# Writing out TensorE's loop over the pairs of a decoder layer, and exchanging two value products

### What is the reference?

```python
def _mha(s, t, kv_w, q_w, o_w, o_b, mask):
    k, v = jnp.split(s @ kv_w, 2, axis=-1)
    q = t @ q_w
    k, v, q = (_heads(k), _heads(v), _heads(q))
    scores = jnp.einsum('bhqd,bhkd->bhqk', q, k) * D ** (-0.5)
    scores = jnp.where(mask[:, None] == 0, -1000000000.0, scores)
    attn = jax.nn.softmax(scores, axis=-1)
    o = jnp.einsum('bhqk,bhkd->bhqd', attn, v)
    return o.transpose(0, 2, 1, 3).reshape(...) @ o_w + o_b

def step(t, p):                      # scanned over the 6 layers
    tn = _ln(t, norm_g, norm_b)
    t = _mha(tn, tn, skv, sq, sow, sob, tgt_mask) + t
    tn = _ln(t, norm_g, norm_b)
    t = _mha(src, tn, ckv, cq, cow, cob, src_mask) + t
    tn = _ln(t, pg, pb)
    return t + (jax.nn.relu(tn @ w1 + b1) @ w2 + b2)
```

### What was edited?

TensorE's loop over pairs becomes a Python loop, so that four copies of its body stand one behind the other inside the loop over layers. The index of the iteration is still computed from the layer's register, and the layer of the next pair now follows from `p` when the program is built. The loops of the other engines stay as they are. Value products 1 and 2 change places in TensorE's order.

```diff
             with pe.Fori(0, L) as l:
-                with pe.Fori(0, PAIRS) as p:
+                for p in range(PAIRS):
                     it = l * PAIRS + p
-                    next_layer = (it + 1) // PAIRS
+                    next_layer = l + (p + 1) // PAIRS
                     at = Place(MAIN_LOOP, it)
...
                     weights("w_o")
                     out_rows(at, [oT[:, c, :] for c in range(HC)], [w_o[:, c, :] for c in range(HC)], slots=OUT_SLOTS)
-                    values(at, (1, 2))
+                    values(at, (2, 1))
 
 
                     normed(at, 0, "sum0")
```

### Where does the old version spend its time?

One profiled execution on the slowest core, in us unless ns is written; L12 is line 12 of the kernel. 1 busy time (PEld: TensorE's weight loads), 2 busy tenths in 40 slices (PEclk: granted clock), 3 DMA queues, 4 the chain that ended last, 5 costly groups with the idle time before them and its releaser, 6 DMA issues.

```text
span 3157.7 us, 72157 instructions
## 1 busy us (share of the span) xinstructions
PE 2910.2 (92%) x23656; PEld 2337.1 (74%) x23656; DVE 1678.7 (53%) x6361; ACT 1300.5 (41%) x4274; POOL 963.0 (30%) x1169
## 2 busy tenths in 40 slices
PE   6675899999999999999999999999999999999999
PEld 4454778778778768778778778778778778777777
DVE  2342546546546546546546546546546546545555
ACT  2222335335335335335335335335344434444444
POOL 0000324324324324324324323323323323323323
PEclk9887899999999999999999999999999999999999
DMA  4002011031111021111022111022111022111010
GB/s 151 26 0 81 1 27 27 2 83 42 55 27 27 2 83 47 50 27 27 2 83 58 39 27 27 2 83 65 32 27 27 2 83 66 31 27 27 2 27 13
DMA packets 132313, 121.56 MB, mean 38 GB/s; under 512 B 15261, under 2 KB 121318, under 8 KB 130278
## 3 DMA queue, kind: packets, MB, share of 16 engines
q1 hardware_dynamic: 131942, 116.53, 14.4%
HBM read 115.59 MB, written 0.92 MB: 37 GB/s over the span
## 4 chain that ended last, share of the span: by engine, by line
issue 51%; POOL 24%; PE 20%; DVE 2%; ACT 1%; POOLq 1%; DMA 0%; SPq 0%; DVEq 0%; ACTq 0%
POOL prob L541 17%; PE proj L581 8%; PE proj L601 3%; POOL prob L511 3%; PE sum L601 3%; PE sum L769 2%; POOL ctx_parts L532 1%; PE proj L573 1%; POOL tw L491 1%; PE score L745 1%; PE tr L756 1%; PE sum L581 1%; DVE qcT L1191 1%; POOLq L540 1%; POOL ctx_parts L529 1%
## 5 line engine op out<-in xcount | busy, mean ns | idle before, releaser
L541 POOL TENSOR_TENSOR prob<-prob,rtotal 128x375 f32<-128x375 f32 x672 | 543.4, 812 | 750.0 <-DVE rtotal L1451 749.0
L961 ACT ACTIVATE prob<-prob,negmax 128x375 f32<-128x375 f32 (+1 forms) x688 | 418.8, 609 | 452.3 <-DVE negmax L1442 421.6
L884 PE MATMUL sum<-pT,ctx 32*128 32x224 f32 (+1 forms) x4608 | 500.6, 358 | 12.6 <-DVE qcT L1434 12.6
L884 PE MATMUL tr<-pT,ctx 32*128 32x224 f32 (+1 forms) x4608 | 500.6, 358 | 0.0
L884 PEld LDWEIGHTS sum<-pT,ctx 32*128 32x128 f32 (+1 forms) x4608 | 417.7, 185 | 73.2 <-issue 53.7
L1442 DVE CUSTOM_DVE_ANT_0 prob<-score,cbias 128x375 f32<-128x375 f32 x672 | 358.3, 533 | 193.5 <-PE score L581 192.1
L884 PEld LDWEIGHTS tr<-pT,ctx 32*128 32x128 f32 (+1 forms) x4608 | 417.0, 185 | 0.0
L581 PE MATMUL score<-ctx_parts,qc_high 128*128 128x376 f32 x1344 | 412.5, 388 | 0.0
L1460 DVE STREAM_TRANSPOSE pT<-prob 128x384 f32<-128x384 f32 x672 | 373.9, 560 | 0.0
L511 POOL TENSOR_TENSOR prob<-prob,rtotal 112x448 f32<-112x448 f32 x200 | 186.4, 932 | 575.8 <-DVE rtotal L1318 575.8
L1032 ACT ACTIVATE prob<-prob,negmax 112x112 f32<-112x112 f32 x800 | 298.9, 377 | 86.3 <-DVE negmax L1336 86.2
(11 more groups left out here) (170 smaller groups left out, 5009.6 us busy)
## 6 DMA issues: line engine op xcount, KB each, us to landing
ctx<-ctx SPq DMA_DIRECT2D x192, 176.0 KB
w_kv<-sa_kv SPq DMA_DIRECT2D x6, 2048.0 KB, 10.0
f<-ff_w SPq DMA_DIRECT2D x12, 1024.0 KB, 9.5
cmask<-ctx_mask SPq DMA_DIRECT2D x24, 375.0 KB, 4.5
w_q<-sa_q SPq DMA_DIRECT2D x6, 1024.0 KB, 11.0
w_o<-sa_ow SPq DMA_DIRECT2D x6, 1024.0 KB, 6.5
c_q<-ca_q SPq DMA_DIRECT2D x6, 1024.0 KB, 7.8
c_o<-ca_ow SPq DMA_DIRECT2D x6, 1024.0 KB, 10.4
```

Source lines behind the costliest of these rows:

```text
L541: pool.tensor_tensor(row, row, rtotal[:, G * SG + i:G * SG + i + 1].broadcast_to([P, S2]), ALU.mult).then_inc(prob_ready, 1)
L884: ins = pe.matmul(bank[:, 0:HT * R], ctx4[keys_of, m // (HALVES // NB), j, :], pT[keys_of, m % 2, :, j * R:(j + 1) * R], start=j == 0, sto ...
L961: act.activation(o, i, ACT.Exp, bias=negmax[0:rows, col:col + 1], scale=scale, accum_out=total[0:rows, col:col + 1]).then_inc(exp_ready, 1)
```

### How long did it take before?

| what | value |
|---|---|
| time, median of 3 | 3152.71 us |
| profiled execution | 3159.5 us, its span 3157.7 us |
| mean granted clock of TensorE | 0.963 of full speed |
| TensorE matmuls busy (PE) | 2910.2 us, 92% |
| TensorE weight loads busy (PEld) | 2337.1 us, 74% |
| VectorE busy (DVE) | 1678.7 us, 53% |
| ScalarE busy (ACT) | 1300.5 us, 41% |
| GpSimd busy (POOL) | 963.0 us, 30% |

### What happened to the run time?

Faster: a run takes 2.4% less time than it did.

The changed kernel takes 3076.5 us, the median of 4 runs (3073.19 to 3079.88), beside 3152.53 us for the kernel before. The ratio is 0.9763, 95% interval 0.9752 to 0.9775: 76 us faster.

What follows compares the result with a forecast made beforehand. The prediction took TensorE as the decoder's bound: 3153 us, less 108 us for 18 turns, plus 32 us for the exchange, gave 3077 us. It forecast 3075 us, 8 times in 10 between 3040 and 3108 us.

Steps and rivals of the forecast that it cites:

- the turn of TensorE's pair loop: At the pair loop's jump back in the decoder: 6.0 us each, 18 of 23 go when written out, 108 us saved.
- 2.75 us of slower matmuls: Behind each turn, at a lowered clock: the value product loses 1.75 us, the 16 output matmuls 1.0 us.
- The strongest way to a slower time: In the longer body: supplying instructions causes the 3.3 us, so nothing is saved; about 3185 us; slower had 0.05.
- The exchange: Value products swapped: copy, normalisation and transposes move back 1.85 us, less 0.52 us: 1.33 us, 24 times, 32 us slower.
- The mis-sized term: Ahead of TensorE's transposes: the proj1 product coming second moves them back by one product, 1.85 us.
- the case that only its price was left: Written-out loop saves nothing because the waits reappear in the longer body; the exchange alone gives about 3185 us.
- The milder fear: Ahead of TensorE's transposes: the longer wait lowers the clock too; no size or separate chance given.

### Why was the prediction right, and where its terms were off?

My sum gave 3077 us, I forecast 3075 us without a reason for the difference, and 3076.5 us was measured. The main cause is the turn of TensorE's pair loop, on an engine that is the bound: with the loop written out alone the kernel took 3048.07 us where the kernel before, timed beside it, took 3150.57: 102.5 us for 18 turns, 5.7 us each.

- **A turn costs its standstill and a low clock behind it.** I had put it at 3.27 us of waiting and 2.75 us of slower matmuls, 6.0 us, 108 us in all. The waits ahead of the first value product fell from 75.2 us in 23 to 16.5 us in 5 with the loop written out alone, 58.7 us for 18 turns. That leaves 43.8 of the 102.5 us, 2.4 us a turn, to the clock. My 2.75 us were read from one of the dearest turns: its first value product took 3.73 us, where the 23 turns of that execution took from 2.99 to 3.73 us. The split was tested without any jump: a plain wait of 4.07 us at each of the 18 places where the turns had been cost 120.6 us, 73.2 us in the waits themselves and 2.6 us behind each. The Trainium skill, "TensorE: Matmul & The Clock Gate", Part 1, says that the array's clock is gated by how busy TensorE has lately been. The runs agree: the granted clock was 0.50 behind the plain wait too, and in the changed kernel it was 1.00 wherever pairs met without a turn.
- **The longer body brings no new stalls of the kind.** The strongest way to a slower time was that 3.3 us comes from supplying so many instructions, so that a body four times as long has such waits inside it. None showed: five waits of about 3 us stayed, at the turns of the layer loop, and no other wait of TensorE's matmuls on "issue" inside the decoder's loop reached 0.8 us, before or after. Each turn that went took two 16 KB packets of instructions with it (243 to 207). I take most of the 3.3 us as the time to fetch the head of the body again. The times of the packets in the trace bear this out: at each of the 23 turns of the kernel before one packet starts 0.07 to 0.39 us after TensorE's last matmul, and the next one only about when TensorE starts again or later; at the 18 plain waits there is none. How much of the 3.3 us is the fetch and how much the branch, no run separates.
- **The exchange costs, through VectorE's order.** VectorE copies the product in proj1 before it normalises the rows that TensorE's next transposes need, and the exchange puts that product second. This held: with the copy moved behind the normalisation the kernel took 3047.05 us and the price was gone. It was set too high, at 1.33 us an iteration and 32 us. The transposes come 0.94 us later, and an iteration inside a layer takes 112.82 us where it takes 111.94 without the exchange: 0.88 us, 21 us in 24 iterations. The two kernels with the loop written out differ by 28.4 us in time and 25.0 us in profiled span. Of the 25.0, 4.1 lie ahead of the decoder's loop, in code that both share; nearly all of the 3.4 us beyond them comes from the choice of execution, since the profiled one of the changed kernel was the fastest of its four (3073.19 us). The mis-sized term is the product, taken as half of 3.69 us, a length that holds the modelled end of the last matmul. The weight loads of a product follow each other every 0.43 us, so one product of four is 1.71 us. TensorE also gained 0.68 us and not 0.52 by not waiting, since its product begins 0.20 us before the addition where it began 0.48 us after it. That makes 1.03 us; the last 0.1 us is probably the first weight load, which the wait had laid bare (0.53 us to the next load and not 0.43).
- **The two misses partly cancel.** By the measured times the turns were put 5.5 us too high and the exchange about 4 us too high; by the iterations the exchange was 11 us too high, and the changed kernel's time holds a few microseconds that the exchange doesn't explain. That the sum came within 1 us is partly luck.
- **The price of the exchange doesn't simply add.** I gave about 3185 us for the case that only its price was left. With the loop kept and the products exchanged the kernel took 3161.89 us, 9 to 11 us slower than before and not 32. The waits came as read (21.9 us more), but 10.6 us came back inside the decoder's loop, where behind 5 of 23 turns the clock did not fall in the profiled execution; that the clock accounts for the whole of it is argued and not tested. The milder fear, that the longer wait ahead of the transposes (1.43 us in each iteration) lowers the clock, didn't come true: in the decoder's loop of the changed kernel the granted clock falls at the five turns that stayed and at the very end, and nowhere else.

### What carries over to other kernels?

On the engine that is the bound, count the loop's turns in the waits ("issue", as often as there are jumps) and read the granted clock of the stretch behind one; a turn cost both, here 3.3 us and some 2.4 us, and writing out the inner loop took them away. On another engine the same turns can be free, as VectorE's 2.44 us were here. Before two pieces of work change places on one engine, look at the order in which the engine that takes them works: an early start that moves the piece the other side waits for is a loss, here 0.88 us an iteration on balance, though a wait of 0.52 us went.

### What was not expected of the hardware?

A standstill of over 3 us did not always lower TensorE's clock. With the products exchanged in the kept loop, standing 3.20 us ahead of the turn at 678.6 us left the clock at 1.00, and standing 3.30 us ahead of the one at 1622.9 us left it at 0.50. It happened with the loop written out too: with VectorE's rows moved ahead of the copy, TensorE stood 3.05 us ahead of the layer's turn at 2590.3 us, the clock stayed at 1.00, and the first value product took 1.94 us. In the profiled execution of the kernel before all 23 turns were followed by slow matmuls, even behind standstills of 2.97 us, and so were all 18 plain waits of about 4.07 us. So a turn's price has a part that varies from turn to turn; in the kept loop with the products exchanged that part was worth some 10 us in one execution. What decides it isn't shown. A standstill of 1.43 us, 24 times in the changed kernel, was followed by no fall of the clock.
